# Splitting the first expert's weights into parts during attention instead of in the routing

### Which function is being tuned?

```python
h = layernorm(x) * (1 + ca) + sa
x = x + ga * attention(h, Wq, Wk, Wv, memory, memory_norm, memory_weight)   # x: 2 x 1024 x 512
h = layernorm(x) * (1 + cb) + sb
logits = h @ gate_w                                # 512 -> 8 experts
top_logits, top_idx = top_k(logits, 2)
cw = zeros.at[tokens, top_idx].add(softmax(top_logits))
for e in range(8):                                 # w0, w1: 512 x 1024, wo: 1024 x 512
    y = (silu(h @ w0[e]) * (h @ w1[e])) @ wo[e]
    out = out + cw[:, e:e+1] * y
x = x + gb * out
```

### Which lines change?

Ten pieces of 1024 words per partition (four of w0, four of w1, two of the first half of wo) are loaded one per group of attention, from group 3 on, into a free place of SBUF. Pool casts and subtracts each, and both parts are stored to a new DRAM tensor, first_parts. The routing's SP queue loads the two parts (2 x 128 x 10240 words, 10.5 MB) into the weight buffer instead of the raw w0 and w1 (4.2 MB), then stores x1 as before. Pool's cuts for expert 0 are gone from the routing and from the experts, as is the load of the half of wo there. The count of loads that the cuts of experts 2, 4 and 6 wait for is lowered by one.

```diff
--- before.py
+++ after.py
@@ -115,6 +115,9 @@
 STEPS = 2 * NQ
 PEAKS = 4 * TPB
 HIGH, LOW = 0, 1
+PIECE = 1024
+PIECES = CUT // PIECE
+FIRST_PIECE = 3
 
 AT_STACK = 4096 + CHUNK
 AT_PROBS = BUFFERS * AT_STACK
@@ -253,6 +256,12 @@
     b_spread = [core.sem(f"b_spread{b}") for b in range(BATCH)]
     STACK_LOADS = 14
 
+    raw = [core.at(28480 + 2048 * u, [PIECE]) for u in range(2)]
+    raw_low = [core.place(f"piece_low{u}", 28480 + 2048 * u, [PIECE], F32R) for u in range(2)]
+    raw_high = [core.place(f"piece_high{u}", 29504 + 2048 * u, [PIECE], F32R) for u in range(2)]
+    piece_loaded, piece_cut = core.sem("piece_loaded"), core.sem("piece_cut")
+    piece_stored = [core.sem(f"piece_stored{u}") for u in range(2)]
+
     def part_count(j, n):
         return 5 * j + min(n, 5)
 
@@ -317,6 +326,21 @@
                         to = stack_q[u][row + PARTS_ROWS + part:row + PARTS_ROWS + part + 1, c, :, :]
                         sp.dma_start(to.bitcast(F32),
                                      of[0:16, n % 2, :].bitcast(F32)).then_inc(shift_loaded, 16)
+
+            def store_piece(n):
+
+                sp.wait_ge(piece_cut, n + 1)
+                for part, of in enumerate((raw_low, raw_high)):
+                    sp.dma_start(dram.first_parts[part, :, n * PIECE:(n + 1) * PIECE],
+                                 of[n % 2][:, :].bitcast(F32)).then_inc(piece_stored[n % 2], 16)
+
+            def load_piece(n):
+
+                wait(sp, piece_stored[n % 2], 32 * (n // 2))
+                source, at = ((dram.w0, n), (dram.w1, n - 4), (dram.wo, n - 8))[n // 4]
+                sp.dma_start(raw[n % 2].rearrange("p (k n) -> p k n", n=source.shape[-1]),
+                             source[0, at * (PIECE // source.shape[-1]) * P:(at + 1) * (PIECE // source.shape[-1]) * P]
+                             .rearrange("(k p) n -> p k n", p=P)).then_inc(piece_loaded, 16)
 
             def spread_gates():
 
@@ -360,6 +384,10 @@
                         sp.dma_start(wmod_b[:, t], wm[3 + t]).then_inc(wmod_b_loaded, 16)
                 if g < SLOT_TILES // 3:
                     clear_slots(g)
+                if FIRST_PIECE < g <= FIRST_PIECE + PIECES:
+                    store_piece(g - FIRST_PIECE - 1)
+                if FIRST_PIECE <= g < FIRST_PIECE + PIECES:
+                    load_piece(g - FIRST_PIECE)
                 if g == 1:
                     sp.wait_ge(unit_free, place["rows",] + 1)
                     for t in range(3):
@@ -370,6 +398,8 @@
                 if g + 1 < GROUPS:
                     load_shift(g + 1, 0)
             sp.wait_ge(slots_zeroed, 16 * (SLOT_TILES // 3))
+            for u in range(2):
+                sp.wait_ge(piece_stored[u], 32 * (PIECES // 2))
             sp.wait_ge(shift_loaded, 64 * 2 * GROUPS)
 
         @block.gpsimd
@@ -450,6 +480,15 @@
                 nc.gpsimd.tensor_tensor(m.gate_b[:, :, :], g, sign, ALU.mult)
                 pool.drain()
 
+            def cut_piece(n):
+
+                pool.wait_ge(piece_loaded, 16 * (n + 1))
+                wait(pool, piece_stored[n % 2], 32 * (n // 2))
+                nc.gpsimd.tensor_copy(raw_high[n % 2][:, :], raw[n % 2])
+                pool.drain()
+                nc.gpsimd.tensor_tensor(raw_low[n % 2][:, :], raw[n % 2], raw_high[n % 2][:, :],
+                                        ALU.subtract).then_inc(piece_cut, 1)
+
             pool.wait_ge(gates_spread, 32)
             rest_of_shift(0, 0)
             stage_values(0)
@@ -459,6 +498,8 @@
                     stage_values(g + 1)
                 if g:
                     add_output(g - 1, 1)
+                if FIRST_PIECE <= g < FIRST_PIECE + PIECES:
+                    cut_piece(g - FIRST_PIECE)
                 if g + 1 < GROUPS:
                     rest_of_shift(g + 1, 0)
                 if g == 2:
@@ -1105,15 +1146,15 @@
         @block.sync
         def _(sp):
 
-            load_weights(sp, m, dram, 0, (W0, W1))
-
+            for part in range(2):
+                sp.dma_start(m.w_parts[:, 0, part, :].bitcast(F32), dram.first_parts[part]).then_inc(m.w_dma[0], 16)
             sp.dma_start(dram.x1.rearrange("(i p) d -> p i d", p=P), m.x[:, :, :]).then_inc(x1_kept, 16)
             sp.wait_ge(x1_kept, 16)
+            sp.wait_ge(m.w_dma[0], 32)
+            sp.sem_inc(m.weights_ready, 1)
 
         @block.gpsimd
         def _(pool):
-            cut_weights(nc, pool, m, 0, (W0, W1), m.weights_ready)
-
             pool.wait_ge(h_kept, TILES)
             pool.wait_ge(m.slots_ready, 1)
             for i in range(TILES):
@@ -1354,7 +1395,7 @@
 
 def loads_until(e, piece):
 
-    return 16 * (3 * (e // 2) + (W0, W1, WO_HALF).index(piece) + 1)
+    return 16 * (3 * (e // 2) - (1 - e % 2) + (W0, W1, WO_HALF).index(piece) + 1)
 
 
 def cut_weights(nc, pool, m, e, pieces, ready):
@@ -1408,7 +1449,7 @@
 
 
             sp.wait_ge(x_loaded[0], 16)
-            load_weights(sp, m, dram, 0, (WO_HALF,))
+            sp.sem_inc(half_ready, 1)
             load_rest(0)
             announce(0)
             load_weights(sp, m, dram, 1, (W0, W1, WO_HALF))
@@ -1428,7 +1469,7 @@
         @block.gpsimd
         def _(pool):
 
-            cut_weights(nc, pool, m, 0, (WO_HALF,), half_ready)
+            pool.wait_ge(half_ready, 1)
             for e in range(1, EXPERTS):
                 cut_weights(nc, pool, m, e, (W0, W1), m.weights_ready)
                 cut_weights(nc, pool, m, e, (WO_HALF,), half_ready)
@@ -1755,6 +1796,7 @@
     dram.q_parts = nc.dram_tensor("q_parts", (2, KV, QUARTERS, NQ, CHUNK), F32, kind="Internal").ap()
     dram.k_parts = nc.dram_tensor("k_parts", (2, KV, BATCH * SEQ), F32, kind="Internal").ap()
     dram.gates_a = nc.dram_tensor("gates_a", (2, BATCH, D), F32, kind="Internal").ap()
+    dram.first_parts = nc.dram_tensor("first_parts", (2, P, CUT), F32, kind="Internal").ap()
     dram.mod_b = nc.dram_tensor("mod_b", (BATCH, 3, D), F32, kind="Internal").ap()
     dram.x1 = nc.dram_tensor("x1", (BATCH * SEQ, D), F32, kind="Internal").ap()
     dram.out = nc.dram_tensor("out", (BATCH * SEQ, D), F32, kind="ExternalOutput").ap()
```

### What did one profiled run look like?

One profiled execution on the slowest core, in us unless ns is written; L12 is line 12 of the kernel. 1 busy time (PEld: TensorE's weight loads), 2 busy tenths in 40 slices (PEclk: granted clock), 3 DMA queues, 4 the chain that ended last, 5 costly groups with the idle time before them and its releaser, 6 DMA issues. The chain is left out here.

```text
span 1788.1 us, 28125 instructions
## 1 busy us (share of the span) xinstructions
PE 1583.7 (89%) x10256; PEld 931.7 (52%) x10257; DVE 912.6 (51%) x1050; ACT 827.0 (46%) x1547; POOL 462.9 (26%) x303
## 2 busy tenths in 40 slices
PE   6878999999999999999471599999999999999960
PEld 3665333333333333333141477777777777777740
DVE  4647789999999999997471011111111111111107
ACT  3431688888888888888440111111121111112112
POOL 0323011411111111111325555172515060600016
PEclk8997699999999999999785799999999999999985
DMA  6354543334444443300313624143232222300028
GB/s 221 128 111 88 126 99 61 60 60 70 65 66 68 66 65 61 60 3 3 140 48 134 219 77 147 52 171 117 76 119 80 94 100 82 117 29 29 18 83 311
DMA packets 68569, 166.54 MB, mean 93 GB/s; under 512 B 10182, under 2 KB 12534, under 8 KB 66944
## 3 DMA queue, kind: packets, MB, share of 16 engines
q1 hardware_dynamic: 52128, 128.09, 28.3%
q10 hardware_dynamic: 11232, 20.45, 3.4%
q0 software_dynamic: 5120, 16.78, 2.6%
HBM read 116.48 MB, written 47.73 MB: 92 GB/s over the span
## 5 line engine op out<-in xcount | busy, mean ns | idle before, releaser
L750 DVE TENSOR_REDUCE arena<-psum 128x1 f32<-128x1024 f32 x512 | 624.5, 1221 | 74.9 <-PE psum L920 70.2
L623 ACT ACTIVATE arena<-psum 128x512 f32<-128x512 f32 x1024 | 555.7, 597 | 100.9 <-PE psum L996 83.6
L1461 PE MATMUL psum<-w_parts,xT_parts 128*128 x1872 | 448.6, 396 | 2.9 <-DVE xT_parts L1591 1.7
L1461 PEld LDWEIGHTS psum<-w_parts,xT_parts 128*128 128x128 f32 x1872 | 347.1, 189 | 73.9 <-issue 3.5
L1012 PE MATMUL psum<-arena 128*32 128x256 f32 x4096 | 332.9, 397 | 9.0 <-ACT arena L594 8.6
L996 PE MATMUL psum<-stack_q,stack_k 50*128 50x512 f32 x1024 | 271.8, 507 | 0.3 <-ACT arena L608 0.2
L920 PE MATMUL psum<-stack_k,stack_q 48*128 48x512 f32 x1024 | 221.2, 413 | 7.6 <-DVE arena L750 6.9
L1604 DVE TENSOR_TENSOR hidden<-hidden,psum 128x512 f32<-128x512 f32 x78 | 53.6, 687 | 334.8 <-PE psum L1461 334.8
L996 PEld LDWEIGHTS psum<-stack_q,stack_k 50*128 50x128 f32 x1024 | 106.4, 186 | 217.6 <-ACT arena L623 195.5
L1368 POOL TENSOR_TENSOR w_parts<-w_raw,w_parts 128x4096 fp32r<-128x4096 f32 (+1 forms) x24 | 181.3, 7554 | 3.5 <-issue 0.2
L1012 PEld LDWEIGHTS psum<-arena 128*32 128x32 f32 x4096 | 82.7, 109 | 185.7 <-issue 125.7
(11 more groups left out here) (164 smaller groups left out, 1127.9 us busy)
## 6 DMA issues: line engine op xcount, KB each, us to landing
w_raw<-in_w SPq DMA_DIRECT2D x16, 2048.0 KB, 7.8
stack_q<-q_parts SPq DMA_DIRECT2D x96, 256.0 KB
slots_x<-arena SPq DMA_DIRECT2D x13, 768.0 KB, 4.1
x_rows<-slots_x ACTq DMA_DIRECT2D x39, 256.0 KB, 2.6
slots_y<-y_rows ACTq DMA_DIRECT2D x39, 256.0 KB, 2.0
w_raw<-in_wo SPq DMA_DIRECT2D x8, 1024.0 KB, 5.6
wo_half<-in_wo SPq DMA_DIRECT2D x8, 1024.0 KB, 5.2
arena<-in_wmod SPq DMA_DIRECT2D x6, 1024.0 KB, 15.0
```

Source lines behind the costliest of these rows:

```text
L623: nc.scalar.activation(probs[s % 2][:, half, h, :], unit_bank(unit), ACT.Exp, scale=DH ** -0.5).then_inc(unit_free, 1)
L750: nc.vector.tensor_reduce(peaks[:, g % 2, column:column + 1], slots[slot_of(p)].rearrange("p b n -> p (b n)"), AX, ALU.max, negate=True).t ...
L1461: last = nc.tensor.matmul(ps, xT[:, u, x_part, k, :], parts[:, buffer, at:at + CHUNK], start=k + p == 0, stop=k == KD - 1 and p == 2)
```

### How fast was the old version?

| what | before |
|---|---|
| median of 3 runs, us | 1797.45 |
| profiled execution, us | 1789.89 |
| its span, us | 1788.1 |
| PE busy, us (share) | 1583.7 (89%) |
| DVE busy | 912.6 (51%) |
| ACT busy | 827.0 (46%) |
| POOL busy | 462.9 (26%) |
| peaks in attention, L750 on DVE, from PSUM | x512, 1221 ns each |
| wo half of the first expert: load issued, cast and subtraction | 1001.39, 1006.68 and 1008.73 us |
| loads of w0 and w1 (2 MB each), issue to landing | 7.7 us |
| store of x1 (4 MB), issue to landing | 12.5 us |
| slots found on DVE (last L1237) | 952.16 us |
| 32 scatters on POOL, L1121, first to last start | 953.35 to 992.79 us |

### Did it help?

Run time went down by 1.3%.

| what | before | after |
|---|---|---|
| median of 4 runs each, same chip, us | 1795.97 | 1772.89 |
| lowest and highest, us | 1790.51 to 1797.67 | 1765.92 to 1785.13 |
| profiled execution, us | 1789.89 | 1777.04 |
| its span, us | 1788.1 | 1775.2 |
| DVE busy | 912.6 | 889.1 |

The ratio after to before is 0.987, with a 95% interval of 0.9822 to 0.9919: 23 us less by the medians, and 14.5 to 32 us less by the interval. Pool does as much as before; VectorE, from which nothing was taken, is busy 23.5 us less.

What follows compares the result with a forecast made beforehand. VectorE's normalising, blocked by Pool, was taken to bound the routing, with TensorE the next limit. 24 us sooner less 3 us at half clock left 21, with attention costing 0 to 3: 1776 us, range 1769 to 1785.

Steps and rivals of the forecast that it cites:

- first ring: Routing: VectorE's normalising of the first four token tiles, freed from Pool's casts and subtractions, would finish 24 us sooner.
- 3 us would be lost on the first tiles: Routing: TensorE's first tiles at half clock, hidden behind Pool before, would now lie on the path, taking off 3 us.
- the loads of 10.5 MB and the store of x1: Routing: loads would take 40 us and x1 another 12.5, up to about 925 us, about when the slots are ready.
- attention would pay 0 to 3 us: Attention: Pool's ten casts and subtractions would block nothing on VectorE; stores and loads would cost 0 to 3 us.
- The feared stall: Attention: pieces delay shift rows or block VectorE, stalling TensorE 2.5 to 3 us in ten groups, ending at 1803; slower 0.04.
- taking the half of wo out of the experts: Experts: expert 0's half of the narrow weights was not waited for, so its removal would give nothing.
- The sum: Whole kernel: 24 us sooner in the routing less 3 us for TensorE's half clock leaves 21 us, predicted 1776 us.

### Why was the prediction right?

The main cause: Pool's casts and subtractions of the first expert's weights, 26 us in the routing, read SBUF and held up VectorE's normalising, whose operations take two tensors from SBUF. With them gone the slots are found 22.05 us earlier within the routing (57.83 instead of 79.88 us). With equal casts and subtractions put back beside the normalising in the changed kernel, the routing took 80.06 us again and the kernel 1.0044 times the time before; with them merely left out of the kernel before, the routing took 57.14 us and the kernel 0.9881 times the time before. With memsets of 22.6 us in their place, which write SBUF and read nothing, the routing took 57.15 us.

- That VectorE would end its first ring (the first four of 16 tiles) 24 us sooner, since its operations only waited for Pool's, was right: 23.78 us by the two timelines. The Trainium skill, page "SBUF — State Buffer", section "Who interferes with whom", has this rule: an instruction of VectorE with two SBUF inputs contends with one of GpSimd that reads SBUF, and not with one that only writes it. The runs agree with both halves of it: 4.08 and 9.30 us beside casts and subtractions that were put back, 0.75 us beside 22.6 us of memsets.
- That 3 us would be lost on the first tiles because TensorE starts at half clock was mis-sized and misplaced. TensorE did start at half clock, but from the end of the first ring to the last logits the time rose by only 0.28 us (29.59 to 29.87). The matmuls that rank the tokens, behind the logits, cost more, and the prediction had no term for them: from the last logits to their result 11.67 us instead of 10.22, with the same 34 matmuls at a clock of 0.50 where it had been 0.66. Together 1.73 us, which leaves 22.05 of the 23.78.
- That the loads of 10.5 MB and the store of x1 would not hold up the scatter was right, but their time was put too high: 52.5 us were expected, and both loads and the store were done 40.5 us after the first issue. So 18.6 us were to spare, and the scatter moved up whole.
- That attention would pay 0 to 3 us held at its low end where the pieces are made: 508.06 us against 507.97 over groups 3 to 15. Pool had been idle where it now works, the shift rows came on time, and VectorE's reductions read PSUM and kept their 1221 ns. The feared stall of 2.5 to 3 us in each of ten groups did not come. With the pieces alone added to the kernel before the ratio was 1.0014 (0.9982 to 1.0046). Ahead of the pieces the matter is open (below).
- That taking the half of wo out of the experts would give nothing agrees with the traces. In the kernel before, Pool had that half in parts at 1013.33 us, and TensorE first used it at 1030.82. From the slots to the end it is 834.83 us against 835.94, and the four other kernels, which run the same experts' matmuls, lie between 835.97 and 838.02.
- The sum: 21 us less and 1776 us were predicted; the routing gave 22.05, and the medians are 23 us apart, at 1772.89. That these agree so well is in part luck. The interval goes from 14.5 to 32 us, the two profiles are 12.9 us apart, and the 21 us came from a first-tile loss put at 3 us instead of 0.28 and a ranking loss of 1.45 us left out.

What stays open is the part ahead of the pieces. It took 328 to 350 us in the six profiles. In the window from 208 to 251 us the clock was between 0.50 and 1.00, and in two of them TensorE stood 5.6 us waiting for a shift row (a small row that Pool prepares for each group and a transfer brings). The four kernels that have the pieces took 338 to 350 us there and the two without them 328 and 331, though the instructions in that part are the same. One profile of each can't tell luck from an effect of the change. The times of all runs point to a loss, though: at the same length of the routing, the kernels with the pieces are some 5 us slower than those without. With the cuts in the routing the medians are 1799.3 and 1798.41 us (10 runs each) against 1793.12 (19 runs); without them they are 1772.89 and 1774.34 (4 runs each) against 1767.81 (4 runs). By that the change gives back some 5 us of its 22 ahead of the first piece, an estimate. Why it would is not shown, and the ratio for the pieces alone does not exclude zero.

### What carries over to other kernels?

When an engine's operation is several times longer than its twin on the same line, look at what Pool does at that moment: if it ends right behind Pool's (0.5 us here), and VectorE has two operands in SBUF, the work is waiting and not slow. Helper work of Pool that reads SBUF belongs beside stages where VectorE reads PSUM, or beside work off the critical path; here even a round trip through DRAM was worth it. A memset beside the normalising was free here; a cast or a subtraction was not. Not tried was the cheaper move of starting the cuts within the routing only behind the last ring: from there to the first scatter there are now 24 us (917.57 to 941.56), the cuts need 26, and VectorE has other work in SBUF there.

### What did the runs show of the hardware that was not expected?

- Two loads of 5.2 MB and a store of 4.2 MB in one queue went through together in 40.5 us, or 363 GB/s, with 459 GB/s in the window of 890 to 895 us; the loads of 2 MB before, each waited for, had a rate of 272 GB/s (2.1 MB in 7.7 us), and the store of 4.2 MB alone 336 GB/s (12.5 us). The DMA share of that window reads 1.06, so its rate is rough.
- A single wait of 5.6 us of TensorE in the first group of attention was followed by half clock until about 251 us, during which each step of the group took 2.16 us instead of 1.24 (start to start of its first matmuls). In another profile, without such a wait, the clock was at 0.50 over the whole window of 208 to 251 us.
- In all six profiles the clock is at 0.50 in the window of 160 to 180 us; what differs is when it rises, and, in the two profiles with the wait of 5.6 us, that it falls back. With the pieces alone the first step at full clock begins at 255.53 us, in the kernel before at 208.78, though TensorE is busy for all of 180 to 200 us in both. Those 46.75 us more at half clock are 21.6 steps of 2.16 us, each 0.92 us longer than at full clock: 20 us by this estimate, and the two profiles differ by 19.14 at the middle of group 3. Stages of the same instructions so differ by up to 22 us from one profile to another, as much as the whole gain, which is why the change had to be read from stage to stage and not from the span.
